# Routed experts: fp16 halves gathered, and the gathered tiles transposed by DMA instead of TensorE

### What does this kernel compute?

```python
# x: (8, 512, 512); ctx: (8, 77, 512)
x = x + attention(layernorm(x))                # latent attention, 16 heads, causal
x = x + cross_attention(layernorm(x), ctx)
x = x + ffn(layernorm(x))

def ffn(x):                                    # 4096 tokens of 512
    xf = x.reshape(-1, C)
    shared_out = silu(xf @ sw1) * (xf @ sw3) @ sw2
    s = sigmoid(xf @ router_w.T)
    _, topk_idx = top_k(s + router_bias, 2)    # 2 of 8 experts
    gates = s at topk_idx, divided by their sum
    comb = one_hot(topk_idx) weighted by gates
    h = gelu(einsum('nd,edh->neh', xf, ew1))   # 512 -> 512, each expert
    y = einsum('neh,ehd->ned', h, ew2)         # 512 -> 512
    routed_out = einsum('ned,ne->nd', y, comb)
    return shared_out + routed_out
```

### What does the change do?

GpSimd makes two fp16 halves of the normalised rows of each batch in the attention stage (`xn16`: a cast and a subtraction over 128 by 2048 elements each), and the store to DRAM takes these, so that a row is 2 by 512 fp16 values, as many bytes as before. In the routed stage the gather fetches such rows. The four PE transposes of the gathered tile, the ScalarE copy and the VectorE subtraction that split it are gone; SyncE instead issues one transposing DMA for each tile, from `xg[k]` (128 by 1024 fp16, SBUF) to `xT[k % 4]` (SBUF), in its queue between the loads of the row lists. It waits for the gather of that tile and for the first product of tile q-4, which frees the buffer; the first product of tile q waits for it. The gather into the ring's buffer waits for the transposing DMA of eight tiles before.

```diff
--- before.py
+++ after.py
@@ -210,6 +210,7 @@
         moments = sb("moments", [P, 3, TT, 2], F32)
         rstd = sb("rstd", [P, 3, TT], F32)
         shift = sb("shift", [P, 3, TT], F32)
+        xn16 = sb("xn16", [P, TT, 2, C], F16)
         x1T = sb("x1T", [P, 2, KT, T], F16)
         xT = sb("xT", [P, 2, KT, T], F16)
 
@@ -245,6 +246,7 @@
             [sem(f"{name}{n + 1}") for n in range(3)] for name in ("ln_stats", "ln_moments", "ln_pool", "ln_scale", "ln_done"))
         stores_passed = sem("stores_passed")
         ones_set = sem("ones_set")
+        xn_high, xn_low = sem("xn_high"), sem("xn_low")
         dve_waits, pool_waits = sem("dve_waits"), sem("pool_waits")
 
         scores_ready, max_done, exp_done = sem("scores_ready"), sem("max_done"), sem("exp_done")
@@ -266,6 +268,7 @@
         x_v = x.rearrange("b (a p) c -> b p a c", p=P)
         x2_v = x2_dram.rearrange("(b a p) c -> b p a c", p=P, a=TT)
         xn_v = xn_dram[0:B * T].rearrange("(b a p) c -> b p a c", p=P, a=TT)
+        xn16_rows = xn16[:].rearrange("p a h c -> p a (h c)")
 
         def of_batch(v, b, names):
             return v[b] if isinstance(b, int) else v[bass.ds(b, 1)].rearrange(f"o {names} -> (o {names.split()[0]}) " + " ".join(names.split()[1:]))
@@ -384,8 +387,8 @@
                         sp.dma_start(ctx_sb[:], of_batch(ctx_in, b - 1, "s c")).then_inc(ctx_loaded, 16)
                         sp.wait_ge(job_done, t.done(("xo", TT - 1)))
                         sp.dma_start(of_batch(x2_v, b - 1, "p a c"), x_res[:]).then_inc(x2_stored, 16)
-                        sp.wait_ge(ln_done[2], b * TT)
-                        sp.dma_start(of_batch(xn_v, b - 1, "p a c"), xn[:]).then_inc(xn_stored, 16)
+                        sp.wait_ge(xn_low, b)
+                        sp.dma_start(of_batch(xn_v, b - 1, "p a c"), xn16_rows).then_inc(xn_stored, 16)
                         sp.wait_ge(job_done, t.done(("x3T", KT - 1)))
                         sp.dma_start(of_batch(xT_dram, b - 1, "p n"), xT[:].rearrange("p h c t -> p (h c t)")).then_inc(xT_stored, 16)
                         for s in (x2_stored, xn_stored, xT_stored):
@@ -452,6 +455,11 @@
                         for tile in range(TT):
                             nc.gpsimd.tensor_tensor(x_res[:, tile], x_res[:, tile], xob_row[:], ALU.add).then_inc(x1_biased, 1)
                         scale_of(2, b - 1)
+                        wait_apart(pool, stores_passed, b, pool_waits)
+                        wait_apart(pool, ln_done[2], b * TT, pool_waits)
+                        nc.gpsimd.tensor_copy(xn16[:, :, 0], xn[:]).then_inc(xn_high, 1)
+                        pool.wait_ge(xn_high, b)
+                        nc.gpsimd.tensor_tensor(xn16[:, :, 1], xn[:], xn16[:, :, 0], ALU.subtract).then_inc(xn_low, 1)
 
                 turns(pool, body)
 
@@ -964,7 +972,7 @@
             def col(name, n=TILES, dt=F32):
                 return inner.enter_context(nc.sbuf_tensor(name, [P, n], dt))
 
-            zeros = bytes_of(10)[:, 0:C]
+            zeros = bytes_of(10)[:, 0:C].bitcast(F16)
             sw_scaled = sem("sw_scaled")
             const_loaded, zero_set, zeros_stored = sem("const_loaded"), sem("zero_set"), sem("zeros_stored")
             consts = col("consts", constants.shape[1])
@@ -1327,7 +1335,7 @@
 
 
 def gather_tile(nc, slot, xn_dram, rows_k, gathered_k):
-    nc.gpsimd.indirect_dma_start(slot, None, xn_dram,
+    nc.gpsimd.indirect_dma_start(slot.bitcast(F16), None, xn_dram,
                                  bass.IndirectOffsetOnAxis(ap=rows_k[:, 0:1].bitcast(mybir.dt.uint32), axis=0)).then_inc(gathered_k, 16)
 
 
@@ -1346,7 +1354,8 @@
         ident = scope.enter_context(nc.sbuf_tensor("r_ident", [P, P], F32))
         made, x_slot_high, x_slot_low = sem("r_made"), sem("x_slot_high"), sem("x_slot_low")
         added = sem("added")
-        xT_ready, xT_high, xT_low = sem("r_xT_ready"), sem("r_xT_high"), sem("r_xT_low")
+        xT_loaded = [sem(f"r_xT_loaded{k}") for k in range(RING)]
+        sp_waits = sem("r_sp_waits")
         h_ready, gelu_done = sem("r_h_ready"), sem("gelu_done")
         hT_ready, hT_high, hT_low = sem("hT_ready"), sem("hT_high"), sem("hT_low")
         y_ready, y_done = sem("r_y_ready"), sem("r_y_done")
@@ -1370,9 +1379,22 @@
                     sp.wait_ge(added, i * 128 + k * 16 - 7 * 16)
                     sp.dma_start(rows[:, k], rows_of(slot_dram, i * 8 + k)).then_inc(rows_loaded[k], 16)
 
+                def transpose_x(i, k):
+                    i, k = i + k // 8, k % 8
+                    q = i * 8 + k
+                    if not (isinstance(q, int) and q < 4):
+                        wait_apart(sp, h_ready, q - 3, sp_waits)
+                    wait_apart(sp, gathered[k], i * 16 + 16, sp_waits)
+                    sp.dma_start_transpose(xT[k % 4].rearrange("p h c t -> p (h c) t"), xg[k].bitcast(F16)).then_inc(xT_loaded[k], 16)
+
+                for k in range(6):
+                    transpose_x(0, k)
                 with sp.Fori(1, Q // 8) as i:
                     for k in range(8):
+                        transpose_x(i, k - 2)
                         load_rows(i, k)
+                for k in (6, 7):
+                    transpose_x(Q // 8 - 1, k)
 
             @block.gpsimd
             def _(pool):
@@ -1384,7 +1406,7 @@
                 def gather(i, k):
                     i, k = i + k // 8, k % 8
                     q = i * 8 + k
-                    wait(pool, xT_ready, q - RING + 1)
+                    wait(pool, xT_loaded[k], i * 16)
                     wait_apart(pool, rows_loaded[k], i * 16 + 16, pool_waits)
                     gather_tile(nc, xg[k], xn_dram, rows[:, k], gathered[k])
 
@@ -1410,13 +1432,6 @@
                 act.wait_ge(raw_loaded[2], 16)
                 nc.scalar.activation(experts[:, X_SLOT, 0], raw_x, ACT.Copy, scale=WSCALE).then_inc(x_slot_high, 1)
 
-                def x_high(i, k):
-                    i, k = i + k // 8, k % 8
-                    q = i * 8 + k
-                    act.wait_ge(xT_ready, q + 1)
-                    wait(act, h_ready, q - 3)
-                    nc.scalar.activation(xT[k % 4][:, 0], bank[k % 2][:].rearrange("p (c t) -> p c t", c=KT), ACT.Copy).then_inc(xT_high, 1)
-
                 def h_high(i, k):
                     i, k = i + k // 8, k % 8
                     q = i * 8 + k
@@ -1431,15 +1446,9 @@
                     wait(act, hT_ready, q - 1)
                     nc.scalar.activation(h_sb[k % 2], bank[2 + k % 2][:], ACT.Gelu, scale=1.0 / WSCALE).then_inc(gelu_done, 1)
 
-                x_high(0, 0)
-                x_high(0, 1)
-
-
                 def ordered(i, k):
                     if not (isinstance(i, int) and i * 8 + k == 0):
                         h_high(i, k - 1)
-                    if not (isinstance(i, int) and i * 8 + k + 2 >= Q):
-                        x_high(i, k + 2)
                     gelu(i, k)
                 turns_all(act, ordered)
                 h_high(0, Q - 1)
@@ -1449,13 +1458,6 @@
                 dve.wait_ge(x_slot_high, 1)
                 nc.vector.scalar_tensor_tensor(experts[:, X_SLOT, 1], raw_x, WSCALE, experts[:, X_SLOT, 0],
                                                ALU.mult, ALU.subtract).then_inc(x_slot_low, 1)
-
-                def x_low(i, k):
-                    i, k = i + k // 8, k % 8
-                    q = i * 8 + k
-                    dve.wait_ge(xT_high, q + 1)
-                    nc.vector.tensor_tensor(xT[k % 4][:, 1], bank[k % 2][:].rearrange("p (c t) -> p c t", c=KT), xT[k % 4][:, 0],
-                                            ALU.subtract).then_inc(xT_low, 1)
 
                 def h_low(i, k):
                     i, k = i + k // 8, k % 8
@@ -1473,14 +1475,9 @@
                     nc.vector.tensor_scalar(y_sb[k % 2], bank[6 + k % 2][:], rows[:, k, 1:2].bitcast(F32), 1.0 / WSCALE,
                                             ALU.mult, ALU.mult).then_inc(y_done, 1)
 
-                x_low(0, 0)
-                x_low(0, 1)
-
                 def ordered(i, k):
                     if not (isinstance(i, int) and i * 8 + k == 0):
                         h_low(i, k - 1)
-                    if not (isinstance(i, int) and i * 8 + k + 2 >= Q):
-                        x_low(i, k + 2)
                     if not (isinstance(i, int) and i * 8 + k < 2):
                         y_out(i, k - 2)
                 turns_all(dve, ordered)
@@ -1490,15 +1487,6 @@
 
             @block.tensor
             def _(pe):
-                def x_transposes(i, k):
-                    i, k = i + k // 8, k % 8
-                    q = i * 8 + k
-                    pe.wait_ge(gathered[k], i * 16 + 16)
-                    wait(pe, xT_low, q - 1)
-                    for c in range(KT):
-                        last = nc.tensor.transpose(bank[k % 2][:, c * P:c * P + P], xg[k][:, c * P:c * P + P], ident[:])
-                    last.then_inc(xT_ready, 1)
-
                 def h_transposes(i, k):
```

(8 more changed lines are left out.)

### What did one profiled run look like?

One profiled execution on the slowest core, in us unless ns is written; L12 is line 12 of the kernel. 1 busy time (PEld: TensorE's weight loads), 2 busy tenths in 40 slices (PEclk: granted clock), 3 DMA queues, 4 the chain that ended last, 5 costly groups with the idle time before them and its releaser, 6 DMA issues. The chain is left out here.

```text
span 2417.2 us, 48487 instructions
## 1 busy us (share of the span) xinstructions
PE 2125.0 (88%) x17162; PEld 1268.5 (52%) x17163; DVE 1381.6 (57%) x2926; ACT 1012.5 (42%) x2024; POOL 571.9 (24%) x500
## 2 busy tenths in 40 slices
PE   4789898899899798988887719999999989999997
PEld 2556566556566566566565404444444445555553
DVE  4788778788788787787785552233222133333332
ACT  3766666556565565566564222111111122222221
POOL 2421020020110200201102037665200124444443
PEclk9999999999999899999998759999999999999999
DMA  4010010200200200102002091333211145444443
GB/s 169 2 39 2 20 72 2 92 2 2 91 2 2 92 2 33 60 2 74 1 1 73 1 177 57 88 124 127 81 44 43 52 118 88 87 87 87 87 87 57
DMA packets 81510, 140.49 MB, mean 58 GB/s; under 512 B 29625, under 2 KB 29625, under 8 KB 79265
## 3 DMA queue, kind: packets, MB, share of 16 engines
q1 hardware_dynamic: 59600, 86.37, 11.5%
q0 software_dynamic: 21712, 51.46, 10.5%
HBM read 84.98 MB, written 52.83 MB: 57 GB/s over the span
## 5 line engine op out<-in xcount | busy, mean ns | idle before, releaser
L524 ACT ACTIVATE probs<-score_bank,neg_max 128x128 f32<-128x128 f32 (+3 forms) x512 | 269.9, 527 | 146.9 <-DVE neg_max L661 142.3
L461 ACT ACTIVATE probsT<-probsT_bank 128x128 f16<-128x128 f32 (+3 forms) x512 | 224.2, 438 | 153.0 <-PE probsT_bank L840 151.0
L667 DVE TENSOR_TENSOR probsT<-probsT_bank,probsT 128x128 f16<-128x128 f32 (+3 forms) x512 | 248.2, 485 | 45.3 <-ACT probsT L461 41.2
L661 DVE TENSOR_REDUCE neg_max<-score_bank 128x1 f32<-128x128 f32 (+3 forms) x512 | 243.4, 477 | 39.9 <-PE score_bank L833 35.1
L402 POOL TENSOR_SCALAR rstd<-moments 128x4 f32<-128x4 f32 x24 | 6.4, 268 | 985.9 <-DVE moments L562 985.5
L840 PE MATMUL probsT_bank<-ident,probs 128*128 128x128 f32 x1280 | 232.3, 280 | 5.8 <-ACT probs L524 5.7
L1274 PE MATMUL ffn_bank<-experts,w 128*128 128x512 f16 x512 | 195.0, 381 | 34.2 <-PEq L999 34.2
L1518 PE MATMUL ffn_bank<-experts,w 128*128 x576 | 218.9, 380 | 4.4 <-DVE w L1457 2.8
L1519 PE MATMUL ffn_bank<-experts,w 128*128 x576 | 218.9, 380 | 0.0
L1520 PE MATMUL ffn_bank<-experts,w 128*128 x576 | 218.9, 380 | 0.0
L831 PE MATMUL score_bank<-latents,left 128*128 128x128 f16 (+3 forms) x512 | 155.9, 305 | 49.9 <-ACT probs L524 33.1
(11 more groups left out here) (278 smaller groups left out, 5389.1 us busy)
## 6 DMA issues: line engine op xcount, KB each, us to landing
experts<-in_ew POOLq DMA_DIRECT2D x13, 1024.0 KB, 5.8
x_in<-in_x SPq DMA_DIRECT2D x8, 1024.0 KB, 5.6
x_res<-in_x SPq DMA_DIRECT2D x8, 1024.0 KB, 7.9
x<-x_res SPq DMA_DIRECT2D x8, 1024.0 KB, 4.3
xn<-xn SPq DMA_DIRECT2D x8, 1024.0 KB, 4.4
xn_transposed<-xT SPq DMA_DIRECT2D x8, 1024.0 KB, 4.3
experts<-xn_transposed SPq DMA_DIRECT2D x8, 1024.0 KB, 5.0
experts<-x SPq DMA_DIRECT2D x8, 1024.0 KB, 5.6
```

The lines of the kernel that those rows point to most:

```text
L461: return nc.scalar.activation(out, in_, ACT.Copy, scale=scale)
L524: nc.scalar.activation(probs[:, k % TT, 0:n], score_bank[k % 2][:, 0:n], ACT.Exp, bias=neg_max[:, k % STEPS:k % STEPS + 1], scale=1.0).the ...
L661: nc.vector.tensor_reduce(neg_max[:, k % STEPS:k % STEPS + 1], score_bank[k % 2][:, 0:n], AX_X, ALU.max, negate=True).then_inc(max_done, 1)
L667: nc.vector.tensor_tensor(probsT[:, j % 4, 1, 0:n], probsT_bank[j % 2][:, 0:n], probsT[:, j % 4, 0, 0:n], ALU.subtract).then_inc(pT_low, 1)
```

### How long did it take before?

| what | before |
|---|---|
| time, median of 3 runs | 2427.29 us (2426.38 to 2428.32) |
| span of the profiled execution | 2417.2 us |
| PE (TensorE) busy | 2125.0 us, 88% |
| DVE (VectorE) busy | 1381.6 us, 57% |
| ACT (ScalarE) busy | 1012.5 us, 42% |
| POOL (GpSimd) busy | 571.9 us, 24% |
| PE busy from 2100 to 2250 us, in the routed stage | 150.00 of 150 us, granted clock 1.00 |
| DVE, ACT, POOL busy there | 49.84, 38.41, 63.13 us |
| share of the 16 DMA engines there | 0.49, 87 GB/s |
| POOL indirect adds, `out<-w,rows` | 72 times, 1577 ns of GpSimd each |

### What was expected?

TensorE bounded the routed stage at 6.05 us a tile, ordered adds close beneath; with the transposing DMA the adds would set 6.61 us. 2427 + 43 (40 routed stage, 3 halves) = 2470 us, between 2402 and 2620 us.

### Faster or slower?

New time over old: 1.0101, so slower.

The changed kernel takes 2449.92 us (median of 4 runs, 2448.99 to 2454.34) against 2426.84 us (2425.33 to 2428.32): 23.1 us more, ratio 1.0101, 95% interval 1.0089 to 1.0114.

A forecast was written before the change was run, and what follows sets the result against it.

The forecast's parts named there:

- What TensorE gains: Routed stage: four f32 transposes, 0.44 us a tile, leave TensorE's path, 6.05 to 5.61 us, 32 us less over 72 tiles.
- The second bound: Routed stage: ordered adds stand 5.66 us apart, so even free DMA gains at most 0.39 us a tile, 28 us.
- What the DMA costs: Routed stage: the transposing DMA's 256 KB take 1.44 us of all engines a tile, at the present DMAs' rate.
- short pieces: Routed stage: short pieces could make the transposing DMA take more than 1.44 us; a quarter of present rate means 5.8 us.
- The step that was mis-sized: Routed stage: two thirds of the DMA's time, about 0.95 us, lengthen the add's landing: 6.61 us a tile, 40 us overall.
- The halves: End of attention stage: GpSimd's fp16 halves delay the last batch's store, 3 us.
- The way out that it named: Routed stage: transposes run in the adds' gaps, about 5.7 us a tile, kernel near 2403 us; chance of faster 0.28.

### Why the kernel became slower, and where the prediction held

**The cause.** The routed stage adds its 72 tiles to the output by indirect DMAs, each of which waits until the one before has landed. Before, an add landed 4.8 us after its issue began, which with some 0.95 us to the next issue is a chain of about 5.8 us a tile, hidden beneath TensorE's 6.05 us. The change gives each tile a transposing DMA on SyncE's queue in place of TensorE's four transposes. It takes 1.44 us of the 16 DMA engines a tile and is mostly issued 0.1 to 0.5 us after an add. The add's landing rises to 5.6 us, the chain to 6.47 us, and it now sets the stage while TensorE, at 5.62 us, waits. With the transposing DMA left out for 68 of 72 tiles and all else as in the changed kernel, the landing was 4.8 us again, a tile 5.79 us, and the kernel 2406.6 us instead of 2449.9. With the transposing DMAs kept and the adds cut to half their columns (which puts the sums in other rows too), TensorE set the tile at 5.63 us and the kernel took 2391.1 us. A spare transposing DMA of the same size, put into the old kernel beside all of TensorE's work, cost 13 us by itself. The fp16 halves without the transposing DMA cost nothing that could be measured (2424.8 us against 2426.4). So the slowdown is the longer landing of an ordered chain of adds, shown from three sides.

**What TensorE gains.** The prediction took four transposes off the path at 0.44 us, 6.05 down to 5.61 us. Right: the first results of the changed kernel came 5.62 us apart, and with halved adds the tile was 5.63 us.

**The second bound.** It said that the ordered adds allow no less than 5.66 us a tile, read from a single pair of adds released by a landing. The bound is there; its mean is 5.79 us, by the run without the transposing DMA. So even with a free transposition the change was worth some 19 us (2425.2 us for the old kernel beside that run, 2406.6 without the DMA), not the 28 to 32 that the arithmetic on one pair and on TensorE allowed.

**What the DMA costs.** It estimated 1.44 us of the engines for 256 KB, from the rate of gather and add. Measured: 1.44 us, but that the figure came out is luck. The bytes are cheaper than it took them for: a plain copy of the same 256 KB, put in the transposing DMA's place, takes 0.71 us and leaves a tile at 6.06 us. The transposing DMA is twice as dear and goes in 1,024 pieces of 256 B at 22 ns each, where the copy had 128 pieces of 2 KB at 88 ns. The prediction named short pieces as what could make it dearer; how much of it is the pieces and how much the transposing is not shown. The Trainium skill, "Advanced Engine Details and Errata", section "X-Bar Transpose (TRN2)", says that such DMAs are as fast as regular ones; here they are not: 1.44 us against 0.71, landing 3.7 to 4.4 us against 2.3. The measurement decides.

**The step that was mis-sized** is how much of it the adds feel. The prediction let two thirds of 1.44 us, 0.95 us, lengthen the landing, for 6.61 us a tile and 40 us over all 72; the two thirds had no measurement behind them. The median landing grew by 0.8 us (4.8 to 5.6) in the middle of the stage, but the mean distance of two adds only by 0.68 us, from 5.79 without the transposing DMA to 6.47 with it. So this term was 0.27 us too high and the bound it was added to 0.13 us too low, and the two errors cancel in part: 6.47 us, 0.42 above before instead of 0.56. And not all tiles pay: the first adds stood 5.84, 5.73 and 5.71 us apart (why these were spared isn't shown), and the last five, with no transposing DMA left beside them, 5.47 to 6.30. From the first add to the last that made 26 us.

**The halves.** For the fp16 halves that GpSimd makes in the attention stage, the prediction counted 3 us for the last batch, whose rows are stored after GpSimd's cast (1.9 us) and subtraction (4.1 us). The traces show 3.95 us there, but the kernel before with only the halves took 2424.8 us against 2426.4, ratio 0.9985 to 1.0004. In the time, the 3 us are not there (at most 1.0 us by the interval); why the traced delay doesn't appear stays open.

With 2470 us forecast and 2449.9 measured, direction and mechanism held, a longer landing of the ordered adds; the rise was 23 us where 43 were forecast, of which the tile's 0.14 us make 10 us, the tiles that don't pay 4, the halves 3, and the difference between the traced 26 us and the 23 of the medians the rest. The way out that it named, transposes that run in the gaps of the adds (2403 us), has no gap to run in: an add is in flight for 5.6 of 6.5 us. Even with the DMA left out the kernel took 2406.6 us.

**Left open:** why the same DMA between two unused buffers of the old kernel landed in 3.2 us and lengthened the adds less (median landing over all adds 5.3 us against 5.5, a tile 0.47 us above 5.79 against 0.68), when its engine time was nearly the same (1.37 us). Nor is it shown what the DMA and the adds contend for: 1.37 and 1.44 us of engine time went with landings as far apart as 5.2 and 5.6 us in the middle of the stage. A moment of issue far from the add wasn't tried.

### What carries over to other kernels?

Before moving work from a busy engine to DMA, look for the chain just beneath that engine: here ordered DMAs with 4.8 us of landing left 0.3 us of room, and both a plain copy and a transposing DMA beside them lengthened the landing (by 0.3 and 0.8 us). Price the move by what the latency-bound DMA feels, and ask for the landing with the new traffic, not for the bandwidth: the mean DMA share was 0.67, and still the chain was slower. Time the move as a plain copy too: of what this one cost, half the engine time and 0.4 us a tile came with the transposing form and not with the bytes. Take the floor of such a chain as a mean over tiles or from a run that exposes it, not from one pair of rows.

### What did the runs show of the hardware?

- A transposing DMA of 128 by 1024 fp16 from SBUF to SBUF held SyncE's queue for 1.24 us, took 1.37 to 1.44 us of the 16 engines and landed in 3.2 to 4.4 us (medians of a stretch); the plain copy of the same bytes held the queue 0.48 us, took 0.71 us and landed in 2.3. The first moved in 1,024 pieces of 256 B (22 ns of an engine each), the second in 128 of 2 KB (88 ns each).
- The landing of the 256 KB indirect add rose with the DMA that ran beside it (medians of a stretch): 4.8 us with the gathers and row loads alone, 5.1 with the copy of 0.71 us, 5.6 with the change's DMA of 1.44 us. But it was 5.2 with the spare DMA of 1.37 us, so engine time alone doesn't give it. Halving the add's own bytes took 1.0 us off (5.6 to 4.6).
- From an add's landing to the next add's start passed 0.9 to 1.0 us where the adds set the pace (landing 5.6 and distance 6.47 us, 4.8 and 5.79, 5.1 and 6.06). In the run without the transposing DMA it made no odds whether VectorE scaled a tile just before the add (5.75 us) or not (5.83).
